# Two-layer graph network on one core: one buffer of running totals in place of two, an earlier bias add, and work moved between GpSimd, ScalarE and VectorE

## What was changed

The two buffers of totals become one, `acc`, with 2 x 896 columns more: the second half's windows are written 896 columns (`SHIFT`) to the right of where the node stands, so that the halves never meet. At the join, VectorE adds the 896 columns behind the shared node back over the seam; from there on each group of nodes lies in one place, either plain or shifted, and a small table `group_at` holds its first column. ScalarE copies each group to `merged` (`align`) in both layers, and TensorE takes it from there: in layer 0 with `n_products` as before, in layer 1 with one transpose for each tile in place of two matmuls.

`hs = x + b2` is made by VectorE in one instruction ahead of the first chunk, with the bias broadcast from PSUM. The join's two products stand ahead of the last sums on TensorE, and VectorE works out the join's exponents ahead of the last `add_windows`. In the last group of layer 1 VectorE subtracts the mean and scales by the reciprocal root, which GpSimd did. One clear of 8192 columns stands in place of two of 6400.

```diff
-        acc = [sb("accA", [P, ACCW]), sb("accB", [P, ACCW])]
+        acc = sb("acc", [P, ACCW + 2 * SHIFT])
+        group_at = sb("group_at", [1, NG], i32)
...
 # gpsimd, after the gathers of layer 0
-            def merge(L, t, rows_):
-                if t < NG:
-                    if t >= 2:
-                        g.wait_ge(L["n_product"], t - 1)
-                    cols = slice(t * GT * P, (t + 1) * GT * P)
-                    g.tensor_tensor(merged[t % 2][0:rows_, :], acc[0][0:rows_, cols], acc[1][0:rows_, cols], ALU.add).then_inc(L["merged"], 1)
...
-            for t in range(NG):
-                g.tensor_tensor(hs[:, t * GT:(t + 1) * GT, :], xs[:, t * GT:(t + 1) * GT, :],
-                                b2b[:, :].unsqueeze(1).to_broadcast([P, GT, D]), ALU.add).then_inc(s_root, 1)
...
 # scalar
+            def group_starts(L):
+                apart(act)
+                _, at_ = nc.values_load_multi_w_load_instructions(group_at[0:1, 0:NG], ...)
+                act.wait_ge(L["join_done"], 1)
+                return at_
+
+            def align(L, at_, t, rows_):
+                if t < NG:
+                    if t >= 2:
+                        act.wait_ge(L["n_product"], t - 1)
+                    act.activation(merged[t % 2][0:rows_, :], acc[0:rows_, ds(at_[t], SHIFT)], ACT.Copy).then_inc(L["aligned"], 1)
...
 # layer 0 epilogue, scalar
             join_exp(L)
+            at_ = group_starts(L)
+            align(L, at_, 0, D + 1)
+            align(L, at_, 1, D + 1)
             for t in range(NG + 2):
...
                     act.activation(prodT[:, :], bank(2, 0, PAIRS * P), ACT.Copy).then_inc(L["prodTs"], 1)
+                align(L, at_, t + 2, D + 1)
                 if 0 <= q < NG:
                     square_and_root(L, q)
...
 # layer 1 epilogue, tensor
-            join_products(L)
-            pe.wait_ge(L["join_done"], 1)
             for t in range(NG):
+                pe.wait_ge(L["aligned"], t + 1)
...
                 for i in range(GT):
-                    for h in range(2):
-                        last = pe.matmul(ps[:, ...], acc[h][:, (t * GT + i) * P:(t * GT + i + 1) * P], ident[:, :], start=h == 0, stop=h == 1)
+                    last = pe.transpose(ps[:, ...], merged[t % 2][:, i * P:(i + 1) * P], ident[:, :])
...
 # vector, ahead of the first chunk
             dve.wait_ge(s_cont, 16)
+            dve.wait_ge(s_x, 32)
+            dve.wait_ge(s_xtd, 32)
+            dve.tensor_tensor(hs, xs[:, :, :], bank(3, 4 * D, 5 * D).unsqueeze(1).to_broadcast([P, NT, D]), ALU.add).then_inc(s_root, 1)
...
 # vector, add_windows
+                if isinstance(k, int) and k == NCH - 1:
+                    join_factors(L)
...
-                        win = acc[h][0:rows_, ds(first[h], NW)]
+                        win = acc[0:rows_, ds(first[h] + h * SHIFT, NW)]
...
 # vector, join_halves: the five small operations on join moved to join_factors
                 for h in range(2):
-                    one = acc[h][0:rows_, ds(at_[0], 1)]
+                    one = acc[0:rows_, ds(at_[0] + h * SHIFT, 1)]
                     chain(dve.tensor_scalar(one, one, join[0:rows_, 6 + h:7 + h], None, ALU.mult))
-                dve.sem_inc(L["join_done"], 1)
-                if L is layers[1]:
-                    return
-                dve.tensor_tensor(merged[0][0:rows_, :], acc[0][0:rows_, 0:GT * P], acc[1][0:rows_, 0:GT * P],
-                                  ALU.add).then_inc(L["merged_0"], 1)
+                seam = acc[0:rows_, ds(at_[0], SHIFT)]
+                dve.tensor_tensor(seam, seam, acc[0:rows_, ds(at_[0] + SHIFT, SHIFT)], ALU.add).then_inc(L["join_done"], 1)
...
 # vector, layer 1 epilogue
-                if f >= 0:
+                if 0 <= f < NG - 1:
                     reciprocal_root(L, f).then_inc(L["root_ready"], 1)
+                elif f == NG - 1:
+                    scale(L, chain, f, hs[:, f * GT:(f + 1) * GT, :]).then_inc(L["last_rows"], 1)
...
-                    mean(L, chain, q).then_inc(L["mean_ready"], 1)
+                    if q < NG - 1:
+                        mean(L, chain, q).then_inc(L["mean_ready"], 1)
+                    else:
+                        centre(L, chain, q)
```

More of the change, by code:

```diff
@@ L19 @@
 GT = 7
+SHIFT = GT * P
 NG = NT // GT
@@ L238, in gnn_kernel @@
         XG = 25
-        xv = acc[0][:, 0:XG * D].rearrange("p (t c) -> p t c", c=D)
+        xv = acc[:, 0:XG * D].rearrange("p (t c) -> p t c", c=D)
         xvd = big[:, NT * D:2 * NT * D].rearrange("p (t c) -> p t c", c=D)
@@ L288, in gnn_kernel @@
             "fwd_done", "max_done", "drop_ready", "bnd_done", "fac_product", "fac_ready",
-            "onehot_ready", "sum_done", "acc_done", "merged_0", "merged", "n_product", "sum_ready", "rows_done",
-            "dve_epi", "centred", "squared", "var_ready", "std_ready", "join_product", "join_done", "join_ready", "join_exp", "rows_low", "rows_high", "rows_kept", "row_list")
+            "onehot_ready", "sum_done", "acc_done", "aligned", "n_product", "sum_ready", "rows_done",
+            "dve_epi", "centred", "squared", "var_ready", "std_ready", "join_product", "join_part", "join_done", "join_ready", "join_exp", "rows_low", "rows_high", "rows_kept", "row_list")
         own = (("xn_ready", "prodT", "prodTs", "w2_product", "x1_ready", "x1_kept", "x1T", "x1Ts", "h_product", "hl_product",
                 "h_ready", "hl_ready", "h_stored", "layer_done"),
-               ("den_out", "share_ready", "mean_ready", "root_ready"))
+               ("den_out", "share_ready", "mean_ready", "root_ready", "last_rows"))
         for L in range(2):
@@ L444, in _ @@
             for g in range(NG):
-                sp.wait_ge(layers[1]["rows_done"], g + 1)
+                if g < NG - 1:
+                    sp.wait_ge(layers[1]["rows_done"], g + 1)
+                else:
+                    sp.wait_ge(layers[1]["last_rows"], 1)
                 full = min(GT, (N - g * GT * P) // P)
@@ L485, in _ @@
             gather(layers[0], NZ, NCH, xtab, z0, XW, layers[0]["sum_done"])
-            def merge(L, t, rows_):
-                if t < NG:
-                    if t >= 2:
-                        g.wait_ge(L["n_product"], t - 1)
-                    cols = slice(t * GT * P, (t + 1) * GT * P)
-                    g.tensor_tensor(merged[t % 2][0:rows_, :], acc[0][0:rows_, cols], acc[1][0:rows_, cols], ALU.add).then_inc(L["merged"], 1)
-            L = layers[0]
-            g.wait_ge(s_x, 32)
-            g.wait_ge(s_w, 160)
-            for t in range(NG):
-                g.tensor_tensor(hs[:, t * GT:(t + 1) * GT, :], xs[:, t * GT:(t + 1) * GT, :],
-                                b2b[:, :].unsqueeze(1).to_broadcast([P, GT, D]), ALU.add).then_inc(s_root, 1)
-            g.wait_ge(L["merged_0"], 1)
-            merge(L, 1, D + 1)
+            L = layers[0]
+            g.wait_ge(s_root, 1)
             for t in range(NG):
@@ L506, in _ @@
                     g.wait_ge(L["centred"], t - 1)
-                g.wait_ge(s_root, t + 1)
                 g.wait_ge(L["xn_ready"], t + 1)
                 g.tensor_tensor(v3(summed[t % 2]), hs[:, t * GT:(t + 1) * GT, :], v3(share[t % 2]), ALU.add).then_inc(L["sum_ready"], 1)
-                merge(L, t + 2, D + 1)
             g.wait_ge(L["h_stored"], 16 * NG)
@@ L526, in _ @@
                                     ALU.mult).then_inc(L["rows_done"], 1)
-                if 0 <= q < NG:
+                if 0 <= q < NG - 1:
                     g.wait_ge(L["mean_ready"], q + 1)
@@ L553, in _ @@
             act.dma_start(xs[0:N - full, NT - 1, :], x[full:N, :]).then_inc(s_x, 16)
-            act.activation(acc[1][:, :], zero[:, :].to_broadcast([P, ACCW]), ACT.Copy).then_inc(s_clear, 1)
             act.wait_ge(s_xtb, 2)
-            act.activation(acc[0][:, :], zero[:, :].to_broadcast([P, ACCW]), ACT.Copy).then_inc(s_clear, 1)
+            act.activation(acc[:, :], zero[:, :].to_broadcast([P, ACCW + 2 * SHIFT]), ACT.Copy).then_inc(s_clear, 1)
             def exp_fac(L, m, u, lag):
@@ L632, in join_exp @@
                 act.activation(join[:, 6:8], join[:, 4:6], ACT.Exp).then_inc(L["join_exp"], 1)
+            def group_starts(L):
+                apart(act)
+                _, at_ = nc.values_load_multi_w_load_instructions(
+                    group_at[0:1, 0:NG], engines=[act.engine], min_val=0, max_val=NPAD,
+                    skip_runtime_bounds_check_because="first columns of node groups")
+                act.wait_ge(L["join_done"], 1)
[5 more added lines that the diff above has]
+                    act.activation(merged[t % 2][0:rows_, :], acc[0:rows_, ds(at_[t], SHIFT)], ACT.Copy).then_inc(L["aligned"], 1)
             def square_and_root(L, t):
@@ L663, in _ @@
                 act.activation(hl[:, q * GT:(q + 1) * GT, :], v3(bank(6 + (NG + q) % 2, 0, GT * D)), ACT.Copy).then_inc(L["hl_ready"], 1)
[L665 to L668, removed]
+            act.wait_ge(L["aligned"], NG)
```

(58 more changed lines are left out.)

## What the kernel has to compute

```python
# layer 0 (N = 6250, D = 64)
h_trans = features @ W_att_w.T + W_att_b
s_src, s_dst = h_trans @ a[:D, 0], h_trans @ a[D:, 0]
e = leaky_relu((s_src[src] + s_dst[dst] + where(edge_types == 0, 5.0, 0.0)) / sqrt(D), 0.2)
exp_e = exp(e - segment_max(e, dst)[dst])
denom = segment_sum(exp_e, dst)
h_msg = features @ W1_w.T + W1_b
h_neigh = segment_sum(h_msg[src] * (exp_e / (denom[dst] + 1e-9))[:, None], dst)
h_out = leaky_relu(features + h_neigh + (features * h_neigh) @ W2_w.T + W2_b, 0.2)
x = layernorm(x + h_out)
# layer 1
h, eh = x @ W_fc.T, edge_attr @ W_fcr.T
alpha = segment_softmax(eh, dst)                 # per feature
agg = segment_sum(alpha * (h[src] + eh), dst)
x = layernorm(x + relu(where(deg > 0, agg + h @ loop_W, h)))
```

## Baseline

| what | value |
|---|---|
| time, median of 3 (lowest to highest) | 4178.31 us (4173.71 to 4178.34) |
| the profiled execution: its own time, its span | 4175.72 us, 4173.8 us |
| busy: GpSimd / TensorE / TensorE weight load | 3060.7 / 2996.9 / 2711.2 us |
| busy: VectorE / ScalarE | 2438.7 / 631.9 us |
| gathers of layer 0 from `xtab` (L478, x1524): busy, idle before them, of that issue | 1439.4, 464.8, 464.2 us |
| gathers from `htab` (L478, x1588): busy, idle before them, of that issue | 1502.8, 504.6, 483.9 us |
| share of the chain that ended last: GpSimd, issue, VectorE | 66%, 23%, 6% |

### Profiler output for the unedited kernel

One profiled execution on the slowest core, in us unless ns is written; L12 is line 12 of the kernel. 1 busy time (PEld: TensorE's weight loads), 2 busy tenths in 40 slices (PEclk: granted clock), 3 DMA queues, 4 the chain that ended last, 5 costly groups with the idle time before them and its releaser, 6 DMA issues.

```text
span 4173.8 us, 81166 instructions
## 1 busy us (share of the span) xinstructions
PE 2996.9 (72%) x15531; PEld 2711.2 (65%) x15532; DVE 2438.7 (58%) x5312; ACT 631.9 (15%) x1593; POOL 3060.7 (73%) x3244
## 2 busy tenths in 40 slices
PE   3766666666666666666678777778887777888885
PEld 3666665666666666666666666667766666767765
DVE  6665555555555555555765555555555555555555
ACT  1110110110010010010131111111111111111111
POOL 6777777777777777777457777777777777777774
PEclk9999999999999999999976766666666767666666
DMA  5222222222222222222033323233233223323321
GB/s 144 44 43 43 42 43 42 42 43 43 42 43 43 41 43 43 42 43 42 17 75 67 70 66 69 67 68 70 66 68 70 66 66 69 69 66 69 70 63 24
DMA packets 413834, 234.25 MB, mean 56 GB/s; under 512 B 303447, under 2 KB 361604, under 8 KB 412901
## 3 DMA queue, kind: packets, MB, share of 16 engines
q0 software_dynamic: 101632, 105.79, 14.0%
q10 hardware_dynamic: 280118, 107.61, 10.0%
q1 hardware_dynamic: 31406, 15.06, 1.4%
HBM read 222.86 MB, written 5.30 MB: 55 GB/s over the span
## 4 chain that ended last, share of the span: by engine, by line
POOL 66%; issue 23%; DVE 6%; DVEq 2%; PE 1%; DMA 1%; ACT 0%; SPq 0%; ACTq 0%; POOLq 0%
POOL zring L478 65%; DVEq L338 1%; DVE ps L1062 1%; DVE arena L1064 1%; DVE arena L1346 0%; DVE ps L1123 0%; PE ps L774 0%; DVE arena L1128 0%; PE ps L833 0%; DMA wl<-in_L_gnn_W_att_b_dram 0%; DMA negd<-arena 0%; DVE small L1231 0%; DMA hh<-in_edge_type_dram 0%; DVE small L1218 0%; DVE accB L1094 0%
## 5 line engine op out<-in xcount | busy, mean ns | idle before, releaser
L478 POOL DMA_INDIRECT zring<-htab,srcT x1588 | 1502.8, 946 | 504.6 <-issue 483.9
L478 POOL DMA_INDIRECT zring<-xtab,srcT x1524 | 1439.4, 944 | 464.8 <-issue 464.2
L774 PE MATMUL ps<-arena,big 128*128 128x32 f32 x3232 | 606.2, 356 | 223.2 <-DVE accB L1094 123.6
L774 PEld LDWEIGHTS ps<-arena,big 128*128 128x128 f32 x3232 | 585.0, 280 | 260.5 <-issue 260.5
L794 PE MATMUL ps<-ident,arena 128*128 128x128 f32 x1616 | 419.0, 441 | 439.3 <-ACT arena L621 439.3
L794 PEld LDWEIGHTS ps<-ident,arena 128*128 128x128 f32 x1616 | 359.7, 327 | 466.1 <-ACT arena L621 397.3
L774 PE MATMUL ps<-arena,zring 128*65 128x32 f32 x3232 | 395.5, 297 | 231.5 <-DVE accB L1094 141.5
L1062 DVE TENSOR_TENSOR_SCAN ps<-neg,arena,ps 128x512 f32<-128x512 bf16 x402 | 517.8, 1288 | 66.1 <-issue 40.0
L774 PEld LDWEIGHTS ps<-arena,zring 128*65 128x65 f32 x3232 | 370.6, 229 | 247.0 <-issue 247.0
L1064 DVE TENSOR_TENSOR_SCAN arena<-neg,ps 128x512 f32<-128x512 bf16 x404 | 493.0, 1220 | 13.9
L758 PEld LDWEIGHTS ps<-drop,pick 128*128 128x128 f32 x1616 | 368.9, 297 | 170.0 <-issue 170.0
(11 more groups left out here) (180 smaller groups left out, 2806.3 us busy)
## 6 DMA issues: line engine op xcount, KB each, us to landing
neg<-negd ACTq DMA_DIRECT2D x808, 64.0 KB
landed<-xtab SPq DMA_DIRECT2D x3072, 0.3 KB
landed<-htab SPq DMA_DIRECT2D x3072, 0.2 KB
big<-in_edge_attr_dram ACTq DMA_DIRECT2D x202, 128.0 KB
arena<-in_edge_attr_dram ACTq DMA_DIRECT2D x200, 128.0 KB
zring<-htab,srcT POOLq DMA_INDIRECT x1588
zring<-xtab,srcT POOLq DMA_INDIRECT x1524, 2.4
big<-sdd SPq DMA_DIRECT2D x1, 3136.0 KB, 11.9
```

Source lines behind the costliest of these rows:

```text
L478: g.indirect_dma_start(zz[k % NZ][0:rows_, s, 0:w], None, tab[:, :], bass.IndirectOffsetOnAxis(ap=srcT[0:rows_, k * SPC + s:k * SPC + s + ...
L774: last = pe.matmul(bank(5 + s % 2, 0, NW)[0:rows_, :], lhs[b][:, s, 0:rows_], oh[s2][:, s, 0:NW], start=s < 2, stop=s >= SPC - 2)
```

## Timing with the edit

About level: a run takes 0.22% less time than it did.

The changed kernel takes 4167.19 us (median of 17 runs, 4163.64 to 4171.48) against 4176.25 us for the kernel before on the same chip (17 runs, 4173.71 to 4178.59): 9.1 us less, ratio 0.9978, 95% interval 0.9971 to 0.9985. The profiled execution is the slowest of the 17, 4171.48 us with a span of 4169.7 us.

The account below looks back on a forecast made before the run. The prediction took GpSimd's back-to-back gathers to bound the kernel for almost all of its span, untouched by the change. Its terms, 5 + 1 + 4 + 2.8 + 0.7 = 13.5 us, gave 4164.5 us, between 4157 and 4170 us 8 times in 10.

Parts of the forecast that it names:

- The stall behind x + b2: Layer 0's tail: VectorE's one-column operation, 7.11 us, stands still behind GpSimd making hs in 7.63 us; some 5 us come back.
- VectorE's add ahead of the first chunk: Before layer 0's first chunk: costs some 3.4 us, but GpSimd has eight ring slots of gathers to issue; counted as nothing.
- The join of layer 0: Loses five small operations, about 1 us, gains an aligned copy beside a replacement seam add; about 1 us in all returns.
- The merges that left GpSimd: Six merges of 2.07 us leave GpSimd and stop stretching VectorE's operations: up to 8 us, of which 4 taken.
- Half the matmuls in layer 1: At the end: 5.38 us of doubled matmuls become half, small operations go, against seam add and copy: 2.8 us.
- forecast as unchanged: Middle groups of layer 1: VectorE's reciprocals bound the pace, so nothing changes there.
- VectorE ends the last group: At the end: VectorE's own centring and scaling instead of GpSimd's 0.94 us ones give 0.7 us.
- The strongest way to no gain: Fourteen aligned copies of 1 us before ScalarE's squares and copies eat nearly all gain: 4178 us; chance of same 0.08.

## Afterwards

### Why the prediction held in its total, and where its steps were off

The forecast was 4164.5 us (4157 to 4170), 13.5 us faster; measured were 4167.19 us, 9.1 us faster. The time lies in the range, partly by luck: the forecast counted from 4178 us, where the kernel before has a median of 4176.25 us over 17 runs, and two errors ran against each other. A price on the gathers of some 4 to 9 us was counted as nothing, and the way out at the end, worth 3 us, was not seen.

**Main cause of the gain.** GpSimd's gathers set the pace wherever they run, so only the stretches without them could shrink, and they did: between the layers from 107.5 to 97.7 us, at the end from 75.6 to 68.9 us in the first pair of profiles, 16.4 us together before rounding (18.1 us in a second profile of the changed kernel). Of this the gathers gave back 9.0 us in layer 0 in the first profile and 5.6 us in the second. Layer 1 took 1.9 and 3.1 us more and the first gather began 1.5 and 2.2 us later, but that is not shown to be the change's doing: with x + b2 moved alone, which leaves layer 1 as it was, layer 1 took 2.9 us more too, and the start moved by as much among kernels that do the same work ahead of it. The profiled spans so differ by 4.1 and 7.1 us, the medians by 9.1 and 10.7 us.

**The stall behind x + b2, forecast 5 us.** GpSimd's 7.63 us of additions held a one-column operation of VectorE for 7.11 us. Without them, the time from the last gather's start to the last add into the totals fell from 28.9 to 23.0 us, 6.0 us before rounding. Moved alone, x + b2 made the stretch between the layers 5.2 us shorter and the kernel 4.3 us faster (ratio 0.9990, interval 0.9980 to 1.0000, with all ten runs below all 31 of the kernel before). The mechanism was right. The Trainium skill's page "SBUF — State Buffer", section "Who interferes with whom", says that a VectorE instruction with two inputs in SBUF contends with a GpSimd instruction that reads SBUF. The trace agrees: the held operation reads `M`, `bnd` and `bndM`, all in SBUF. It was held until the last of GpSimd's seven additions had ended, not for one of them, which took 1.12 to 1.15 us.

**VectorE's add ahead of the first chunk, counted as nothing.** This step failed. It argued that eight ring slots of gathers cover 3.4 us of delay. They do: no gather of layer 0 had over 0.32 us of idle time before it. The price lies elsewhere. In each chunk of layer 0 VectorE compares `iota` with `relC` for 0.43 us. If a gather begins 0.06 to 0.23 us behind the start of that comparison, it ends 0.8 us behind the comparison's end and takes up to 1.20 us instead of 0.94 us (172 of 172 such gathers in eight profiles), and as the gathers stand back to back, each such delay stays in the time. The whole change had 57 and 33 of these drawn-out gathers in layer 0 in two profiles, and with the last group of layer 1 put back on GpSimd there were 38. With x + b2 put back on GpSimd and the rest of the change kept there were 12; with x + b2 moved alone 15; before, 11. Four profiles of kernels with both parts so had 28 to 57 (the fourth without the pair of products), three without one of the parts 11 to 15. With the comparison left out 3 were left, and layer 0's gathers took 1986.2 us, as before. So, by one or two profiles of each kernel, early x + b2 together with the rest costs the gathers 4 to 7 us (1991.7 to 1995.0 us against 1987.6 us), about what ending the stall brings, and putting it back left the kernel about as fast (4167.94 us, 0.9971 of the kernel before, interval 0.9960 to 0.9982, beside 0.9974 for the whole change). In this company no gain from the largest expected term was measured.

The timeline of the changed kernel at one such meeting, first VectorE's row and then GpSimd's:

```profile
1309.02 0.43 DVE L1150 TENSOR_TENSOR ps<-iota,relC 128x256 f32<-128x256 f32 x1 [1.45 <-issue]
```

```profile
1307.84 0.95 POOL L483 DMA_INDIRECT zring<-xtab,srcT  x1 [0.30 <-issue]
1309.10 1.16 POOL L483 DMA_INDIRECT zring<-xtab,srcT  x1 [0.30 <-issue]
1310.56 0.95 POOL L483 DMA_INDIRECT zring<-xtab,srcT  x1 [0.30 <-issue]
```

The comparison starts 0.08 us ahead of the gather and ends at 1309.45 us; the gather takes 0.22 us more, and the next one starts that much later.

What brings more comparisons to that point is not shown. The steps from one comparison to the next repeat every eight chunks. Six of the eight are, as medians, 9.0, 8.5, 8.8, 9.8, 10.2 and 14.0 us in the first profile of the changed kernel, and nearly so in its second and with the last group put back on GpSimd. They are 9.0, 8.5, 8.8, 8.8, 8.8 to 9.5 and 15.4 to 16.2 us in the kernel before, with x + b2 moved alone, and with only x + b2 put back. With the whole change VectorE waits for landed rows in more of these steps (three or four of eight, against one or two), which may tie it to the gathers' pace. Why that needs both the early x + b2 and the rest of the change stays open.

**The join of layer 0, forecast 1 us.** From the last add into the totals to the first matmul of the epilogue 4.2 us became 3.75 us: 0.5 us. The small operations went ahead of the last sums, but the copy of 0.96 us and its hand-over were new. The term was half as large as forecast.

**The merges that left GpSimd, forecast 4 us.** From that matmul to layer 1's first gather 74.3 us became 71.0 us in the first profile, 3.3 us less, and 68.8 us in the second, 5.5 us less. The scaling on VectorE, 1.97 us long when beside a merge, is back at 625 ns; the aligned copies of 0.94 us stand on the chain that ended last in the first group and in two or three later ones. The size was about right.

**Half the matmuls in layer 1, forecast 2.8 us.** From the last add into the totals to the first copy out of PSUM 8.4 us became 5.6 us: 2.9 us before rounding. From that copy to the end of the last group's residual sum, forecast as unchanged, 42.8 us stayed 42.9 us.

**VectorE ends the last group, forecast 0.7 us.** This term was too small by some four to five times. It counted only the faster operations, and from the last group's residual sum to the end of the final multiplication they did bring 0.7 us (4.8 to 4.1 us). But from that multiplication to the end of the span 6.5 us became 3.5 us. With only this part put back on GpSimd the stretch from the last gather to the end went from 69.2 to 72.6 us, with 6.45 us behind GpSimd's last operation, and the kernel from 4167.63 to 4170.34 us. So the part is worth 2.7 to 3.7 us, most of it because GpSimd no longer finishes last: its closing DRAIN ends 6.2 us behind its last operation in every profile, and with GpSimd last the program waits 2.9 us for it alone.

**The strongest way to no gain** was aligned copies on the path for 1 us each. Seven copies of 0.94 us stood in layer 0, and its epilogue was shorter all the same. What took back part of the gain, the drawn-out gathers, was in no term and no rival.

### What to carry to other kernels

Where one engine issues back to back and sets the pace, count what every operation of the other engines does to each single issue: 0.2 us met 50 times weighs as much as a stall of 7 us that everybody sees. Compare the mean of the pacing row (944 against 951 ns here) before explaining the rest. When a suspect always travels with a neighbour, take each away by itself: the pair of products looked guilty, but with it left out 28 drawn-out gathers stayed, and with the comparison 0.57 us ahead of it left out only 3. Test a part both alone and taken out of the whole: moved alone x + b2 gained 4.3 us, and taking that move out of the whole cost nothing that was measured.

### What the runs showed of the hardware

- In these kernels an indirect gather on GpSimd is held up by VectorE only at its start: the comparison delayed 172 of the 172 gathers of layer 0 that began 0.06 to 0.23 us after it, each to about 0.8 us behind the comparison's end, and none of those during which it began. A gather took 0.94 us when VectorE's scans (1.29 and 1.22 us), the pair of products or the product with `pe_` were under way, each of which reads one tensor from SBUF and one from PSUM, and up to 1.20 us when the comparison of two SBUF tensors had begun just ahead of it. Additions of two SBUF tensors of only 128x8, 0.16 to 0.25 us long, drew out none. The section "Who interferes with whom" of the Trainium skill's page "SBUF — State Buffer" states that an instruction of VectorE with at most one SBUF input, outside the two-port modes, does not contend with GpSimd; the trace agrees, with 3 drawn-out gathers left once the comparison was gone, all beside first chunks whose products read two SBUF tensors.
- A kernel in which GpSimd's operation is the last ended 6.4 to 6.5 us behind it (three profiles); with VectorE's last, the end came 3.5 us behind it (five profiles), with the same final store. GpSimd's closing DRAIN ended 6.2 us behind its last operation in all eight.
